# Another order of loads, splits and copies ahead of the first attention of a two-layer kernel

## The chip, the cores and the metric

One core of a Trainium2 chip runs the kernel. The metric is the device time of one execution in microseconds (us), given as the median of several runs. TensorE (PE) multiplies matrices, VectorE (DVE) and ScalarE (ACT) work element by element, GpSimd (POOL) does such work too, and SyncE (SP) does nothing but issue transfers and wait.

## The reference

Two cross-attention layers in a row, on `x` of shape (4, 1024, 320) with a context of 64 rows of 192 channels for each of the 4 batch elements. Cut to what matters:

```python
# layer 0: 20 heads of 16, all 64 context rows
q = x @ Wq; k = ctx @ Wk; v = ctx @ Wv
out = softmax(q k^T / 4) v            # per head
x = out @ Wo + bo + x
# layer 1: 8 heads of 40, 60 context rows, and a second path over the last 4 rows (tokens)
hs   = mha(x @ Wq, enc @ Wk, enc @ Wv)
ca   = mha(mha(ca_q1, x, x) @ Wq, tok @ Wk_ca, tok @ Wv_ca)
x = (hs + ca) @ Wout + b_out + x
```

## The kernel before

Everything is kept transposed: features on partitions (320 in three tiles of 128, 128 and 64), the 1024 queries of a batch element as two halves of 512 columns. Layer 0 of one half goes through these steps, whose names stand in the order table `START`:

- `split0`: x is split into a high part `XH` (rounded to the matmul's float32r, by ACT) and a low part (`XL`, and for the third feature tile rows 64 to 127 of `XH`).
- `project0` t = 0, 1, 2: the query projection, 8 matmuls each over `WqH`/`WqL` and `XH`/`XL`. The last four of t = 0 are the first to need the low part. The result is split again into `q0H` (ACT) and `q0L` (DVE).
- the **stack** `QS0`: for each of the 10 pairs of heads 32 feature rows of q high, q low, q high (segments of 32 partitions) and, in partitions 96 to 115, the softmax shift. In `START` the stack is made by way of DRAM: six stores into `scratch_Q`, then three loads of 640 KB; in the loop over the batch it is made on the chip by 30 copies of 64 KB.
- `keys`, `blocks0`: the context's keys (`kT`, six matmuls) are cut into masked blocks `KB0H` by POOL; through DRAM (`store_keys`, `load0`) they come back as `KTS`, from which POOL makes `KS0`.
- `maxima0` qt = 0 to 3 (scores for the row maxima, reduced by DVE into `nmax0`), `shift0` (the maxima are transposed, copied by ACT and spread by three transfers over the stack's rows 96 to 115).
- `attend0` parts 0 to 6: scores `sT` 0 to 9 over stack and `KS0`, exponentials by ACT, their sums, values, normalisation; then `output0` with `Wo0`.

Between these stand, in `START` alone, the products of the context (`context_keys`, `context_queries`, `context_values`, `values0_of`), which the later loop reads from DRAM: `store_context` writes them and counts on `stored`, and `context_done` waits for that. `hold` issues matmuls of 384 columns whose result nobody reads, `warm` such of 512 columns at the start.

Each engine runs its own part of the steps in the order of `START`, then a loop of three passes over `STEADY`, then `LAST`. The order is written out by hand in these tables; waits are semaphore counts. SP issues the loads in the order of `LOADS`: `load_first(0)`, `(1)`, `(2)` are the groups of `LOADS_OF`. PE's context products use four banks in turn, each with a wait until DVE has read the bank's last product (`fill_read`); layer 0 uses three banks, `R0`.

Of the kernel before, what the change touches and what calls it, by code (L numbers as in the profile page):

```python
# [188 lines left out]
START = [("warm",), ("clear",), ("load_first", 0), ("keys", 0), ("store_keys",), ("load_first", 1), ("split_query",), ("split0", 0, 0), ("load0", 0),  # L189
         ("blocks0", 0),  # L190
         ("project0", 0, 0, 0), ("project0", 0, 0, 1), ("project0", 0, 0, 2), ("values0_of", 0),
         ("tables", 0), ("split_weights", 0, "Wo0"), ("maxima0", 0, 0, 0), ("split0", 0, 1), ("keys", 1), ("maxima0", 0, 0, 1),
         ("context_keys",), ("hold", 0, 4), ("maxima0", 0, 0, 2), ("hold", 0, 3), ("maxima0", 0, 0, 3), ("hold", 0, 5), ("shift0", 0, 0), ("load_first", 2), ("tokens_split",),
         ("context_queries",), ("context_values", 0), ("attend0", 0, 0, 0), ("values0_of", 1), ("attend0", 0, 0, 1),
         ("context_values", 1), ("values0_of", 2), ("attend0", 0, 0, 2), ("context_values", 2), ("values0_of", 3),
         ("context_values", 3), ("store_context",), ("attend0", 0, 0, 3),
# [64 lines left out]
LOADS = (("keys", ("ctxD", "Wk0")), ("query", ("Wq0",)), ("x0", ("X",)), ("first", ("mKB0", "Wv0", "mV0", "ident", "bo0")),  # L261
         ("attend", ("ones0", "OH0", "E0", "Wo0")), ("x1", ("X",)), ("context", ("Wk1", "m8", "Wkca", "Wvca")),
         ("values", ("Wq1T", "Wv1", "mV1", "W2", "tok")),
         ("second", ("W1", "ones1", "mKB1", "mCAS", "OH1", "E1", "bo1", "EX")))
LOADS_OF = LOADS[0:6], LOADS[6:8], LOADS[8:]
# [4 lines left out]
def layers(nc, a, scr, out):  # L270

    with ExitStack() as ctx:
# [119 lines left out]
        keys_stored, stack_out, stack_here = sem("keys_stored"), sem("stack_out"), sem("stack_here")  # L392
# [45 lines left out]
        def half(s):  # L438
            return slice(s * HALF, (s + 1) * HALF)
# [32 lines left out]
        def _(sp):  # L472
# [34 lines left out]
            def project0(b, s, t):  # L507

                R0.wait_read(sp, b, "q", s, t)
                if isinstance(b, int):  # L510
# [8 lines left out]
                    sp.wait_ge(stack_out, s * 96 + 96)  # L519
# [75 lines left out]
        def _(pool):  # L595
# [78 lines left out]
            def split0(b, s):  # L674

# [11 lines left out]
        def _(act):  # L687

            def split_weights(i, k):
                if k == "Wo0":  # L690
                    act.wait_ge(here["attend"], here_all["attend"])
# [37 lines left out]
            def project0(b, s, t):  # L729
# [4 lines left out]
                nc.scalar.copy(q0H[:, t], R0.bank("q", s, t)[:]).then_inc(q0_hi, 1)  # L734

# [931 lines left out]
```

## Time and profile before

| | |
|---|---|
| median of 3 runs | 657.47 us (653.62 to 660.52) |
| the profiled execution | 658.34 us, span 656.7 us |
| PE busy | 603.2 us (92% of the span) |
| DVE / ACT / POOL busy | 359.9 / 294.2 / 97.0 us |
| DMA in the first two of 40 slices | 256 and 293 GB/s |

The profile shows one execution. PE's busy share is high throughout, so what matters is where it waits and at which clock it runs; the change touches the first 80 us alone (the rest of the instruction streams is the same), and the stretches there are read in the section after the next.

### The profile page before, as it was taken

Reading aid. Unit: us, or ns where it says so; the run is one execution under the profiler, and the core shown is the slowest. Engines: PE = TensorE matmul, PEld = TensorE weight load, DVE = VectorE, ACT = ScalarE, POOL = GpSimd, SP = SyncE. Lnnn points to the kernel's source line nnn. Section 1 sums busy time; section 2 is a strip of 40 time slices with the busy share of each in tenths; the row PEclk is TensorE's granted clock in tenths of the full one; section 3 lists DMA queues with packets and bytes.
Section 4 is the critical chain, followed back from the end, with each engine's and each line's share of the span. In section 5 each row is a group of like instructions: output and inputs, shape, how many; then the busy total and the mean of one; then the engine's idle time right before and its main releaser. Section 6 shows DMA issues by size and latency. Waiting matters only on the chain.

```text
span 656.7 us, 10764 instructions
## 1 busy us (share of the span) xinstructions
PE 603.2 (92%) x3772; PEld 422.8 (64%) x3772; DVE 359.9 (55%) x658; ACT 294.2 (45%) x587; POOL 97.0 (15%) x79
## 2 busy tenths in 40 slices
PE   6889999899999998999999998999999988999795
PEld 4766676576557765676557766676557766675474
DVE  4553572656773456356773456356773556367504
ACT  2312545543445546443445545443455545433261
POOL 4250440013022010023022010023022010000000
PEclk8887999999999999999999999999999999999998
DMA  8984664014300433014300333014300331000002
GB/s 256 293 175 126 200 195 96 1 44 125 83 1 1 102 96 119 1 46 125 83 1 5 97 112 103 1 46 132 76 1 7 99 111 51 1 12 1 1 1 80
DMA packets 35887, 51.05 MB, mean 78 GB/s; under 512 B 12467, under 2 KB 16995, under 8 KB 35840
## 3 DMA queue, kind: packets, MB, share of 16 engines
q1 hardware_dynamic: 34592, 45.65, 26.1%
q0 software_dynamic: 1248, 4.72, 2.2%
q8 instruction: 36, 0.59, 0.4%
q14 instruction: 11, 0.09, 0.0%
HBM read 21.78 MB, written 12.22 MB: 52 GB/s over the span
## 4 chain that ended last, share of the span: by engine, by line
PE 71%; DVE 12%; ACT 6%; issue 5%; DMA 4%; POOL 1%; SPq 0%; DVEq 0%; ACTq 0%; POOLq 0%
PE bank L1223 50%; PE bank L1448 7%; PE bank L1312 3%; PE bank L1156 2%; DMA QS<-nmaxT 2%; DVE nmax L985 2%; DMA X_sb<-in_xT 1%; PE bank L1171 1%; PE bank L1266 1%; ACT loaded_P L755 1%; DVE x1T L1134 1%; ACT recH L763 1%; DVE cmax L1090 1%; DVE nmax L1058 1%; DVE PO L1070 1%
## 5 line engine op out<-in xcount | busy, mean ns | idle before, releaser
L755 ACT ACTIVATE loaded_P<-bank 128x512 f32<-128x512 f32 x80 | 43.0, 600 | 51.6 <-PE bank L1223 51.6
L1090 DVE TENSOR_REDUCE cmax<-bank 128x1 f32<-128x512 f32 x96 | 59.9, 680 | 8.0 <-PE bank L1223 7.6
L844 ACT ACTIVATE PO<-bank 128x384 f32<-128x384 f32 x128 | 52.7, 508 | 25.6 <-PE bank L1223 25.3
L677 POOL TENSOR_TENSOR XL<-X_sb,XH 128x1024 fp32r<-128x1024 f32 x8 | 18.9, 2358 | 250.9 <-ACT XH L727 250.9
L985 DVE TENSOR_REDUCE nmax<-bank 128x8 f32<-128x512 f32 x64 | 40.6, 681 | 24.3 <-PE bank L1223 24.3
L1448 PE MATMUL bank<-PO,X1N_sb 128*64 128x192 f32 x512 | 48.5, 332 | 0.0
L1448 PEld LDWEIGHTS bank<-PO,X1N_sb 128*64 128x64 f32 x512 | 34.1, 136 | 11.5 <-issue 7.9
L1223 PE MATMUL bank<-GS_sb,CAS_sb 127*128 127x512 f32 x96 | 35.5, 436 | 1.7 <-DVE x1T L1083 0.2
L1223 PE MATMUL bank<-PO,V_sb 128*128 128x512 f32 x80 | 36.1, 597 | 0.5 <-DVE cmax L1090 0.5
L1223 PE MATMUL bank<-QS,KS_sb 116*128 116x512 f32 x80 | 29.2, 444 | 7.4 <-DMA QS<-nmaxT 2.9
L734 ACT CAST q0H<-bank 128x512 fp32r<-128x512 f32 x24 | 14.1, 587 | 48.7 <-PE bank L1223 48.7
L1037 DVE SCALAR_TENSOR_TENSOR X_sb<-bank,bo_sb,X_sb 128x512 f32<-128x512 f32 x24 | 18.0, 750 | 31.1 <-PE bank L1223 31.0
L1050 DVE TENSOR_TENSOR q1L<-bank,q1H 128x512 fp32r<-128x512 f32 x24 | 16.6, 692 | 33.3 <-ACT q1H L796 33.3
L1223 PE MATMUL bank<-CAS_sb,GS_sb 128*128 128x384 f32 x128 | 31.6, 359 | 0.8 <-DMA CAS_sb<-cmaxT 0.3
L815 ACT ACTIVATE PO<-bank 128x512 f32<-128x512 f32 x32 | 19.1, 597 | 26.2 <-PE bank L1223 26.2
L1223 PE MATMUL bank<-XH,Wq0H 128*128 128x512 f32 x72 | 26.2, 419 | 4.5 <-issue 4.5
L763 ACT ACTIVATE recH<-rec,group_rows 128x128 fp32r<-128x128 f32 x64 | 20.4, 392 | 21.6 <-DVE rec L1064 20.6
L796 ACT CAST q1H<-bank 128x512 fp32r<-128x512 f32 x24 | 14.2, 591 | 34.7 <-PE bank L1223 34.7
L1223 PE MATMUL bank<-q0H,Wo0H 128*128 128x512 f32 x72 | 25.5, 409 | 3.0 <-ACT q0H L777 2.6
L1223 PEld LDWEIGHTS bank<-CAS_sb,GS_sb 128*128 128x128 f32 x128 | 22.3, 188 | 8.7 <-ACT PO L844 4.0
L668 POOL TENSOR_TENSOR CAS_sb<-TOK_sb,mCAS_sb 96x1536 fp32r<-96x1536 f32 x4 | 11.0, 2749 | 110.0 <-PE bank L1223 109.9
L976 DVE TENSOR_TENSOR q0L<-bank,q0H 128x512 fp32r<-128x512 f32 x16 | 11.0, 691 | 29.7 <-ACT q0H L734 29.7
(178 smaller groups left out, 1309.0 us busy)
## 6 DMA issues: line engine op xcount, KB each, us to landing
QS<-q0H SPq DMA_DIRECT2D x132, 64.0 KB, 2.0
X_sb<-in_xT POOLq DMA_DIRECT2D x6, 768.0 KB, 6.0
out_T<-x1T SPq DMA_DIRECT2D x8, 512.0 KB, 3.3
QS<-scratch_Q SPq DMA_DIRECT2D x6, 640.0 KB, 9.1
QS<-q0L SPq DMA_DIRECT2D x48, 64.0 KB, 2.0
X_sb<-in_xT SPq DMA_DIRECT2D x2, 768.0 KB, 9.0
QS<-nmaxT SPq DMA_DIRECT2D x8, 160.0 KB
scratch_V<-early_V SPq DMA_DIRECT2D x1, 1280.0 KB, 6.9
```

The costliest lines, as they stand in the source:

```text
L677: nc.gpsimd.tensor_tensor(XL[:], X[:, 0:2, half(s)], XH[:, 0:2].bitcast(F32), ALU.subtract)\
L755: R0.read(nc.scalar.activation(P0[:, i], R0.bank("sT", s, i)[:], ACT.Exp, scale=SCALE0), "sT", s, i)
L763: nc.scalar.activation(recH[:, c], rec[:], ACT.Copy, scale=group_rows[:, c:c + 1]).then_inc(rec_hi, 1)
L815: R1.read(nc.scalar.activation(P1[:, p], R1.bank("sT", s, p)[:], ACT.Exp, scale=SCALE1), "sT", s, p)
L844: R1.read(nc.scalar.activation(PCA[:, n % CSLOTS], R1.bank("csT", p, kt)[:, 0:PC], ACT.Exp, scale=SCALE1), "csT", p, kt)
L985: R0.read(nc.vector.tensor_reduce(nmax0[:, qt, 8 * t:8 * t + 8], R0.bank("max", s, qt, t)[:].rearrange("p (h k) -> p h k", k=NK), axis=AX. ...
L1037: R0.read(nc.vector.scalar_tensor_tensor(x, R0.bank("wo", s, t)[:], bo0[:, t:t + 1], x, ALU.add, ALU.add), "wo", s, t)
L1050: R1.read(nc.vector.tensor_tensor(q1L[:, t], R1.bank("q", s, i)[:], q1H[:, t].bitcast(F32), ALU.subtract), "q", s, i)
L1090: R1.read(nc.vector.tensor_reduce(cmax2[:, m, s:s + 1], R1.bank("cmax", m, s)[:], axis=AX.X, op=ALU.max), "cmax", m, s)
L1223: last = nc.tensor.matmul(ring.bank(*name)[0:rows, 0:cols], lhsT, rhs, start=(i == 0), stop=(i == len(parts) - 1))
L1312: last = nc.tensor.matmul(sums0[32 * c:32 * c + 32, 0:P], OH0[:, p], P0[:, p, P * c:P * c + P], start=(p == 0), stop=(p == PAIRS0 - 1))
L1448: last = nc.tensor.matmul(sums1[64 * i:64 * i + 64, 0:C], X1N[:, kt, head:head + 64], PCA[:, n % CSLOTS, C * i:C * i + C], start=(kt == 0) ...
```

## The change

- Loads: `Wq0` and x's first half come first, then the context and its key weights. All context weights follow in the same part. `bo0`, `Wo0` and x's second half move into the last part, which SP issues behind the three transfers of `shift0`.
- The first half's projection t = 0 stands ahead of the `keys` products; `WqL` and the low part of x's first half are made by DVE, which had the first already; POOL no longer makes this low part.
- The first half's stack is made by 30 copies on the chip: 20 issued by SP, 10 (the third segment) by ACT in the new step `third_rows`. The second half's stack still goes by way of `scratch_Q`.
- `warm` has 26 matmuls for 16; around the two halves of `context_keys` PE has 5 + 8 `hold` matmuls for 4.
- ACT and POOL split `Wo0` behind `store_context`, and x's second half behind `attend0` part 3.

```diff
-START = [("warm",), ("clear",), ("load_first", 0), ("keys", 0), ("store_keys",), ("load_first", 1), ("split_query",), ("split0", 0, 0), ("load0", 0),
...
+START = [("warm",), ("clear",), ("load_first", 0), ("split_query",), ("split0", 0, 0), ("project0", 0, 0, 0), ("keys", 0), ("store_keys",),
+         ("blocks0", 0), ("project0", 0, 0, 1), ("project0", 0, 0, 2), ("third_rows",), ("load0", 0), ("values0_of", 0),
...
+LOADS = (("query", ("Wq0",)), ("x0", ("X",)), ("keys", ("ctxD", "Wk0")), ("first", ("mKB0", "Wv0", "mV0", "ident")),
+         ("context", ("Wk1", "m8", "Wkca", "Wvca")), ("attend", ("ones0", "OH0", "E0")),
+         ("values", ("Wq1T", "Wv1", "mV1", "W2", "tok")), ("output", ("bo0", "Wo0")), ("x1", ("X",)),
          ("second", ("W1", "ones1", "mKB1", "mCAS", "OH1", "E1", "bo1", "EX")))
-LOADS_OF = LOADS[0:6], LOADS[6:8], LOADS[8:]
+LOADS_OF = LOADS[0:7], LOADS[7:]
...
             def project0(b, s, t):
 
                 R0.wait_read(sp, b, "q", s, t)
-                if isinstance(b, int):
+                if isinstance(b, int) and s:
...
                     for seg, x in zip(SEG, (q0H[r, t], lo, q0H[r, t])):
+                        if isinstance(b, int) and seg is SEG[2]:
+
+                            continue
                         sp.dma_start(QS0[seg, p].bitcast(F32), x.bitcast(F32)).then_inc(stack_here, 16)
...
+            def third_rows():
+                for t in range(3):
+                    act.wait_ge(q0_hi, t + 1)
+                    for j, p in enumerate(pairs_of(t)):
+                        act.dma_start(QS0[SEG[2], p].bitcast(F32), q0H[32 * j:32 * j + 32, t].bitcast(F32))\
+                            .then_inc(third_here, 16)
...
+            def split0(b, s):
+                if isinstance(b, int) and b + s == 0:
+                    dve.wait_ge(x_hi, 1)
+                    nc.vector.tensor_tensor(XL[:], X[:, 0:2, half(0)], XH[:, 0:2].bitcast(F32), ALU.subtract)\
+                        .then_inc(x_lo, 1)
+                    nc.vector.tensor_tensor(XH[64:P, 2], X[64:P, 2, half(0)], XH[64:P, 2].bitcast(F32), ALU.subtract)\
+                        .then_inc(x_lo, 1)
...
             def output0(b, s, t):
+                if isinstance(b, int) and b + s + t == 0:
+                    dve.wait_ge(here["output"], here_all["output"])
```

On PE the place is the first projection, before and then now. `early_ctxD,early_Wk` are the key products, `XH,Wq0H` the projection, `early_Wv` the first value product; PE's row ahead of the first shown is the last of `warm`.

```order
3 L1156 MATMUL bank<-early_ctxD,early_Wk 128x256 [waits here_keys]
4 L1156 MATMUL bank<-early_ctxD,early_Wk 128x256 x5
5 L1223 MATMUL bank<-XH,Wq0H 128x512 [waits l0_bank0_read,x_hi,query_split]
6 L1223 MATMUL bank<-XH,Wq0H 128x512
7 L1223 MATMUL bank<-XH,Wq0L 128x512 [waits query_split]
8 L1223 MATMUL bank<-XH,Wq0L 128x512
9 L1223 MATMUL bank<-XH,Wq0L 128x512 [waits x_lo]
10 L1223 MATMUL bank<-XH,Wq0H 128x512
11 L1223 MATMUL bank<-XL,Wq0H 128x512 x2
12 L1223 MATMUL bank<-XH,Wq0H 128x512 [waits l0_bank1_read]
```

```order
3 L1244 MATMUL bank<-XH,Wq0H 128x512 [waits l0_bank0_read,x_hi,query_split]
4 L1244 MATMUL bank<-XH,Wq0H 128x512
5 L1244 MATMUL bank<-XH,Wq0L 128x512 [waits query_split]
6 L1244 MATMUL bank<-XH,Wq0L 128x512
7 L1244 MATMUL bank<-XH,Wq0L 128x512 [waits x_lo]
8 L1244 MATMUL bank<-XH,Wq0H 128x512
9 L1244 MATMUL bank<-XL,Wq0H 128x512 x2
10 L1178 MATMUL bank<-early_ctxD,early_Wk 128x256 [waits here_keys]
11 L1178 MATMUL bank<-early_ctxD,early_Wk 128x256 x5
12 L1244 MATMUL bank<-XH,Wq0H 128x512 [waits l0_bank1_read]
```

The six key products moved from ahead of the projection to between its first and second tile.

On SP the place is from the key loads to the shift; in the first fence the stack by way of DRAM ahead of the shift, in the second the shift with the moved loads behind it.

```order
38 L515 DMA scratch_Q<-q0H 64x512
39 L521 DMA QS<-scratch_Q 32x10x512 [waits stack_out]
40 L521 DMA QS<-scratch_Q 32x10x512 x2
41 L534 DMA QS<-nmaxT 20x2x512 [waits shift_ready]
42 L534 DMA QS<-nmaxT 20x3x512
43 L534 DMA QS<-nmaxT 20x4x512
44 L487 DMA loaded_W<-in_W 128x1104
```

```order
45 L505 DMA KTS<-scratch_KT 32x2x64
46 L505 DMA KTS<-scratch_KT 32x4x64 x2
47 L505 DMA KTS<-scratch_KT 32x2x64
48 L537 DMA QS<-nmaxT 20x2x512 [waits shift_ready]
49 L537 DMA QS<-nmaxT 20x3x512
50 L537 DMA QS<-nmaxT 20x4x512
51 L487 DMA bo_sb<-in_bo 128x3
52 L487 DMA loaded_Wo<-in_Wo 128x1152
53 L482 DMA X_sb<-in_xT 128x3x512
54 L487 DMA loaded_W<-in_W 128x1104
```

The three large loads out of `scratch_Q` are gone from ahead of the shift; the 20 copies `QS<-q0H` and `QS<-q0L` now stand ahead of the nine `KTS` loads, and `bo0`, `Wo0` and x's second half behind the shift.

## Rows read from the trace of the kernel before

**Rows 1.** Windows: length, busy PE, PEld, DVE, ACT, POOL; PE clock, DMA share, GB/s.

```profile
0.00:9.60 9.60, 8.00 (x28) 6.27 (x28) 5.91 (x17) 2.44 (x2) 4.88 (x6) 1.00 0.69 218
9.60:14.00 4.40, 0.00 (x0) 0.00 (x0) 2.15 (x4) 1.47 (x1) 0.00 (x0) 0.73 1.09 254
...
17.80:25.20 7.40, 7.40 (x24) 5.78 (x24) 1.40 (x3) 1.78 (x4) 3.22 (x6) 0.73 1.06 293
...
35.50:39.40 3.90, 3.90 (x15) 3.36 (x14) 3.17 (x5) 0.00 (x0) 3.90 (x2) 0.56 0.62 148
39.40:45.70 6.30, 6.30 (x37) 4.30 (x36) 2.63 (x9) 1.89 (x3) 1.89 (x2) 1.00 1.07 212
45.70:50.80 5.10, 2.09 (x6) 1.15 (x6) 0.98 (x2) 1.68 (x3) 0.00 (x0) 0.84 1.08 156
50.80:56.00 5.20, 5.20 (x12) 3.38 (x11) 0.49 (x1) 1.68 (x3) 0.00 (x0) 0.50 0.43 149
```

**Rows 2.** The chain that ended last, first 100 us: start, length, what.

```profile
3.19 9.27 DMA X_sb<-in_xT
...
42.12 7.88 DMA QS<-nmaxT
...
50.84 2.13 PE bank L1156 x4
```

**Rows 3.** Timeline, start of the program: start, busy, engine, line, what [idle before].

```profile
6.84 2.75 PE L1156 MATMUL bank<-early_ctxD,early_Wk 96*128 96x256 f32 x12
...
8.28 1.15 ACT L700 CAST Wq0H<-loaded_Wq 128x1152 fp32r<-128x1152 f32 x1 [6.12 <-DMA loaded_Wq<-in_Wq]
...
8.44 0.42 DVE L910 TENSOR_TENSOR early_kT0L<-bank,early_kT0H 128x256 fp32r<-128x256 f32 x1
...
12.48 1.47 ACT L727 CAST XH<-X_sb 128x1536 fp32r<-128x1536 f32 x1 [3.06 <-DMA X_sb<-in_xT]
...
16.47 1.26 POOL L680 TENSOR_TENSOR XH<-X_sb,XH 64x512 fp32r<-64x512 f32 x1
...
18.52 2.85 POOL L640 TENSOR_TENSOR KB0H_sb<-early_kT0H,mKB_sb 128x512 fp32r<-128x512 f32 x3
...
25.91 0.49 DVE L921 TENSOR_TENSOR V_sb<-bank,early_mV 128x320 f32<-128x320 f32 x1
```

**Rows 4.** Timeline, the same subtraction on DVE, in the layers' later steps.

```profile
75.31 0.69 DVE L1032 TENSOR_TENSOR q0H<-loaded_P,q0H 64x512 fp32r<-64x512 f32 x1
...
83.44 1.22 DVE L1042 TENSOR_TENSOR X1L<-X_sb,X1H 128x1024 fp32r<-128x1024 f32 x1 [1.70 <-ACT X1H L783]
```

**Rows 5.** Timeline, DVE from the second maxima to the shift.

```profile
35.55 1.29 DVE L985 TENSOR_REDUCE nmax<-bank 128x8 f32<-128x512 f32 x2 [0.74 <-PE bank L1223]
...
37.36 1.29 DVE L985 TENSOR_REDUCE nmax<-bank 128x8 f32<-128x512 f32 x2 [0.52 <-PE bank L1223]
...
39.37 1.05 PE L1266 MATMUL bank<-ident_sb,nmax 128*20 128x128 f32 x8
```

**Rows 6.** Timeline: SP's key rows, stack, context stores, and POOL's `KS0`.

```profile
20.35 4.25 SPq L505 DMA_DIRECT2D KTS<-scratch_KT  x9
...
32.66 2.32 POOL L644 TENSOR_TENSOR KS_sb<-KTS,mKS 96x1280 fp32r<-96x1280 f32 x1 [11.28 <-DMA KTS<-scratch_KT]
...
36.01 1.33 SPq L521 DMA_DIRECT2D QS<-scratch_Q  x3
...
47.83 7.14 SPq L541 DMA_DIRECT2D scratch_KT<-early_kT1H  x1
...
77.74 0.62 SPq L559 DMA_DIRECT2D KT<-scratch_KT  x1
```

**Rows 7.** Copies of the stack on the chip, by tile: ns min/median/max, first and last start.

```profile
L529 SPq DMA_DIRECT2D QS<-q0H x22: 507/590/592, 150.8 to 169.8; - x22
```

**Rows 8.** The loop's shift: SP's issue, and PE's scores that wait for it.

```profile
171.51 2.54 SPq L534 DMA_DIRECT2D QS<-nmaxT  x3
...
175.31 0.49 PE L1223 MATMUL bank<-QS,KS_sb 116*128 116x512 f32 x1 [0.47 <-DMA QS<-nmaxT]
```

More of the change, by code:

```diff
@@ L186, in names_of @@
             yield name
-START = [("warm",), ("clear",), ("load_first", 0), ("keys", 0), ("store_keys",), ("load_first", 1), ("split_query",), ("split0", 0, 0), ("load0", 0),
[L190 to L193, printed above, removed]
+START = [("warm",), ("clear",), ("load_first", 0), ("split_query",), ("split0", 0, 0), ("project0", 0, 0, 0), ("keys", 0), ("store_keys",),
+         ("blocks0", 0), ("project0", 0, 0, 1), ("project0", 0, 0, 2), ("third_rows",), ("load0", 0), ("values0_of", 0),
+         ("tables", 0), ("maxima0", 0, 0, 0), ("keys", 1), ("maxima0", 0, 0, 1),
+         ("context_keys", 0), ("hold", 0, 5), ("context_keys", 1), ("hold", 0, 8), ("maxima0", 0, 0, 2), ("hold", 0, 3), ("maxima0", 0, 0, 3), ("hold", 0, 5), ("shift0", 0, 0), ("load_first", 1), ("tokens_split",),
          ("context_queries",), ("context_values", 0), ("attend0", 0, 0, 0), ("values0_of", 1), ("attend0", 0, 0, 1),
          ("context_values", 1), ("values0_of", 2), ("attend0", 0, 0, 2), ("context_values", 2), ("values0_of", 3),
-         ("context_values", 3), ("store_context",), ("attend0", 0, 0, 3),
[1 row of a table added]
          ("split_weights", 1, "W2"), ("attend0", 0, 0, 4),
@@ L391, in layers @@
         STORES = 16 * (2 + 4 + B)
-        keys_stored, stack_out, stack_here = sem("keys_stored"), sem("stack_out"), sem("stack_here")
+        keys_stored, stack_out, stack_here, third_here = (
+            sem(k) for k in ("keys_stored", "stack_out", "stack_here", "third_here"))
         shift_here = [sem(f"shift_here{i}") for i in range(3)]
@@ L690, in split_weights @@
                 if k == "Wo0":
-                    act.wait_ge(here["attend"], here_all["attend"])
+                    act.wait_ge(here["output"], here_all["output"])
                 elif k == "W1":
@@ L917, in split_query @@
                     .then_inc(query_split, 1)
+            def split0(b, s):
+                if isinstance(b, int) and b + s == 0:
+                    dve.wait_ge(x_hi, 1)
[3 more added lines that the diff above has]
+                        .then_inc(x_lo, 1)
             def values0_of(b):
@@ L1134, in final @@
                     R1.read(nc.vector.tensor_tensor(x, R1.bank("fin", s, t)[0:r], x, ALU.add), "fin", s, t)
-            run(dve, {"clear": clear, "keys": keys, "split_query": split_query, "values0_of": values0_of,
+            run(dve, {"clear": clear, "keys": keys, "split_query": split_query, "split0": split0, "values0_of": values0_of,
                       "context_keys": context_keys, "tokens_split": tokens_split, "context_queries": context_queries,
@@ L1164, in warm @@
                 pe.wait_ge(warm_ready, 1)
-                for _ in range(16):
+                for _ in range(26):
                     nc.tensor.matmul(sums0[:], recH[:, 0], recH[:].rearrange("p c q -> p (c q)"), start=True, stop=True)
@@ L1184, in values0_of, with context_keys @@
                 fill(P, F, [(raw["ctxD"][:, k, b, :], raw["Wv0"][:, k, :]) for k in range(2)])
-            def context_keys():
-                for name in ("Wkca", "Wvca"):
-                    for t in range(3):
-                        fill(ROWS1[t], B * T, [(raw[name][:, k, TILE1 * t:TILE1 * t + ROWS1[t]], toks[k])
-                                               for k in range(2)])
+            def context_keys(i):
+                name = ("Wkca", "Wvca")[i]
+                for t in range(3):
+                    fill(ROWS1[t], B * T, [(raw[name][:, k, TILE1 * t:TILE1 * t + ROWS1[t]], toks[k]) for k in range(2)])
             def context_queries():
```

39 lines of the change are left out of this document (19 added, 20 removed), and 1 row of the table START.

## The prediction

> **What bounds the kernel now.** I read the windows of the first 66 us, then the chain that ended last, then the timelines around its long pieces. The rest of the program is the same in both kernels, so only what this stretch gives back counts. The windows [rows 1] show four places where PE either waits or runs at half its clock. From 9.6 to 14 us it does nothing while the DMA engines are full (share 1.09), and the granted clock falls; over 17.8 to 25.2 it averages 0.73 (part of it at 1.2 GHz, the rest at 2.4). From 35.5 to 39.4 it is 0.56. From 45.7 to 50.8 PE works 2.09 of 5.10 us. From 50.8 to 56.0 PE is always busy, at a clock of 0.50. The chain [rows 2] says what is waited for: x's first half (issued 3.19, landed 12.46), then PE work, then the shift's transfer (7.88 us, landed 50.0).
>
> **Loads and the first projection.** x's first half now stands behind 576 KB of `Wq0` alone; the context and its key weights, 672 KB or 0.69 MB, go behind it. At the 218 to 254 GB/s of [rows 1] they took 2.7 to 3.2 us, so x lands at about 9.35 for 12.46. Bounds: the issue alone moves up by two issues of about half a us each, so x could land as late as 11.5; clearing all that was moved beside it would bring it below 8.5. `Wq0` lands about 2 us earlier as well; its cast (1.15, [rows 3]) is over long before x. ACT's cast of x takes 1.47 [rows 3], to 10.85. The low part is the same subtraction that DVE does later in 1.22 and 0.69 [rows 4], where POOL had taken 3.8 with gaps (from the cast's end at 13.95 to 17.74, [rows 3]). So the low part is there at 12.85 for 17.74: 4.9 us earlier. POOL is idle then; DVE has done `WqL` before x lands. Cover for `warm`: its ten more matmuls, at the rate of the key products which they replace there (2.75 us for 12, [rows 3]), end at about 9.3, so they delay nothing.
>
> Now the price: the key products, 2.75 us in PE's idle time before, stand on the path between t = 0 and t = 1. PE has a gap from 9.3 to 10.9 and one from 11.8 to 12.85. Before, a gap of 4.4 us brought the clock down [rows 1]; I take it that these two do as well, and that it is back after about as long as before (about 4 us of steady work), at 17. Then t = 0 ends at 15.0, the keys at 18.9 (some of them at half rate), t = 1 and 2 at 22.7 (16 matmuls, 3.7 us), the value product at 23.8. POOL's key blocks are a new wait in the same place: DVE splits the keys until 19.9 (six instructions of 0.42, [rows 3], behind t = 0's low part), POOL copies its mask (0.7, the gap from 17.74 to 18.52) and multiplies for 2.85 [rows 3], to 23.55. The first maxima need both, so POOL is 0.25 us off being the bound. What stays: DVE begins the value product's masking at 24.15 for 25.91 [rows 3], **a gain of 1.8**. If x lands at 11.5 it is -0.4; if the clock doesn't fall, 4.1.
>
> **Maxima.** From there DVE is the bound until 34.8, unchanged in its work; then it waited 0.74 and 0.52 us for PE at half clock [rows 5]. PE's new `hold` matmuls (5 and 8 of about 0.2 us) fill the wait for DVE in the middle and end at about 32.75, ahead of DVE's 33.05, so they cost nothing unless the clock is low; then eight of them take 3.1 us and push the maxima by 1.5. I take the clock as high and keep 0.1 to 0.3 us of waiting: **a gain of 1.0** (0 to 1.3). The shift's transposes start at 36.6 for 39.37 [rows 5].
>
> **Stack and shift.** Before, PE came to the first scores at 45.7, 6.35 us behind the start of the shift's transposes, and waited: the three `scratch_Q` loads were issued at 36.01 [rows 6], moved 1.97 MB at 212 GB/s [rows 1], and the shift's transfers ran behind and beside them, with the next loads coming after. The fourth score ended at 50.8. Now the stack's copies are issued from 16.5 (t = 0's low part) on. Each takes SP 0.59 us [rows 7]: 8, then the two key stores, then 8 and 4 more, which ends at 29.2. Behind them are queued nine `KTS` loads (4.25 us of issue, [rows 6]), to 33.5, and POOL's last product (2.32, [rows 6]) for `KS0`; with the 2 to 3 us that such transfers take in a queue that is empty, `KS0` is done at 38 to 39. ACT's ten copies have no row, since ACT issues none before. Bound them by SP's quickest and slowest issues: 0.44 each (the `scratch_Q` loads, [rows 6]) and 0.85 (the shift's, [rows 8]), from 23 to 27.4 or 31.5. I take SP's 0.59, as the queue is emptying; behind them wait only `tables` (1.8 us), then the shift's copy at 37.7. All of that ends ahead of the 42.95 at which PE comes to the scores (36.6 + 6.35). In the loop, where the stack is made in this way, the shift's second transfer was there 3.8 us after the first was issued (171.51 to 175.31, [rows 8]); that makes 42.1 here. So PE goes through four scores in 1.35 us, to 44.3, where before it took from 45.7 to 50.8: **a gain of 3.8** (2 if the shift takes 2 us more).
>
> The Trainium skill, SBUF — State Buffer, section "The DMA setup-cost knee", speaks against this part: it wants few large transfers, since each pays about 2 us, and gives 64 KiB ones about 138 GB/s. As an estimate by that page the 30 copies would take 14.2 us, for the 11.8 that SP's 20 issues take by [rows 7]; both end before 33, and the sum is the same only because nobody waits for the stack before 42.95.
>
> **The clock behind it.** From 50.8 to 56.0 PE worked without a gap at 0.50 [rows 1], after the waits for the stack. With those gone PE has had no gap since 28 us and should stay at 2.4 GHz: 5.2 us of work become 2.6. Next in line there is DVE, busy 0.49 of these 5.2 us, and ACT with 1.68; neither fills 2.6. **A gain of 2.6** (0 to 2.6).
>
> **What moved behind.** ACT's cast of x's second half (1.47) and POOL's split of it now lie at the end of the scores. ACT has 2.3 us there between the last exponential and the first value copy, and puts 2.5 in: **a loss of 0.2**. `Wo0` is needed by ACT at about 51 and x's second half at 58; issued at 41.5 and 42, 1.4 MB at 212 GB/s are there at 48.5. POOL's `Wo0L` and `XL` follow in idle time.
>
> **Sum.** 1.8 + 1.0 + 3.8 + 2.6 - 0.2 = 9.0 us off the profiled execution's 658.34: **649.3**. By the median (657.47) it would be 648.5; the three runs differ by 7, so this difference says nothing. Taking all low ends together the gain is 1.2 (657.1), all high ends 11.6 (646.7).
>
> **The rivals.** (a) The clock doesn't fall in the first projection: the two gaps are 1.6 and 1.05 us, where the one before was 4.4. Then the first term is 4.1: **647.0**.
>
> (b) x is there much earlier, since the DMA engines could be faster with nothing else ahead. If x were there at 7.0, when ACT's cast of `Wq0` ends, the low part would follow at 10.5, PE would have no gap worth the name, and DVE would reach the masking at 19.3: a first term of 6.6 and **644.5**. Against it: between 0 and 9.6 us, with the engines at full share for two thirds, 218 GB/s were moved [rows 1]. The same page of the Trainium skill ("The DMA setup-cost knee") gives 2 us and 436 GB/s for a large transfer, by which, as an estimate, `Wq0` and x would be there at about 7; no row of this trace comes to such a rate over a whole load.
>
> (c) x lands at 11.5, as only the issue moves: the other loads interleave with it anyway. For it: x took 9.27 us [rows 2], which is more than the bytes ahead of it explain. **651.5**.
>
> (d) The clock is not won: it stays low where it is low now, in the maxima and in the stretch from 50.8. Then the second and fourth terms go: **652.9**.
>
> (e) The change doesn't do what it says: the stack is there, but the scores wait for `KS0`, since `KTS` is now issued 13 us later, behind the copies. If its loads take the 8 us that they took here (issued to 24.6, POOL started at 32.66, [rows 6]), `KS0` is done at 44; PE waits 1.2, and the clock may fall behind it: **651 to 653**.
>
> (f) Slower: what was moved behind the shift delays `stored`. Behind the shift stand 3.7 MB (`Wo0` 576 KB, x 768, the last group 1,212, key and token stores 1,056), then 2.5 MB of value stores. ACT's `X1H` waits for `stored` and for `output0`, and starts at 81.9 (DVE's 83.44 less a cast, [rows 4]); `stored` came at 77.7 [rows 6]. In my forecast it is needed at 72.9 and comes at about 69 to 70. At the lowest rate of a busy stretch, 148 GB/s [rows 1], and with SP blocked at the first key store for 7.14 us again [rows 6], it comes at 41 + 25 + 7 + 17 = 90. From 72.9 on each us counts in full, from 81.9 on the kernel is slower than before: 17 lost less 9 won is **666**. Against it: 2.3 MB of the 3.7 were issued behind the shift before as well, and `stored` still came 4 us ahead of its use.
>
> **Chances.** Forecast 0.40; (a) 0.17; (b) 0.06; (c) 0.10; (d) 0.16; (e) 0.06; (f) 0.05. The range from 645 to 656 leaves out (f) and most of (b), and holds both ends of the terms but for the last us. A measurement of this kernel tells about 1% (6.6 us) from no change: the forecast is faster by more, but near enough that a tenth of it counts as the same; (a) and (b) are faster, (c) is on the line; (d) and most of (e) are within. That makes faster 0.64, same 0.31, slower 0.05.
>
> **What would show it.** In the profile after: x landed by 9.4 and the low part on DVE in 1.9 us; the masking of the first values at about 24; DVE without idle time ahead of the last four maxima; no wait of PE at the first four scores of layer 0, and a granted clock of 1.00 from 28 us on; `KT` out of scratch issued ahead of 72.9. The prediction is wrong if PE waits at the key blocks beyond 24, if `hold` meets a low clock, or if the kernel from `output0` on takes longer than before.

## The result

The changed kernel takes **664.65 us** (median of 4 runs, 662.55 to 670.93), the kernel before, run beside it, 657.54 (653.62 to 660.52): a ratio of 1.0132, with a 95% interval of 1.0096 to 1.0168. It is 7 us slower, where 649.3 was forecast. The profiled execution took 665.49 with a span of 663.8, against 658.34 and 656.7 before; the two spans differ by 7.1, and this is what has to be found.

### The profile page after: what moved, and what is told of

The parts are those of the page before. It is cut to its first block, busy times and chain, and to the rows that moved or that the text cites. A ratio compares the mean times of both kernels' runs of the same rounds, so it can differ in the third digit from the quotient of the medians.

```text
span 663.8 us, 10824 instructions
## 1 busy us (share of the span) xinstructions
PE 606.0 (91%) x3791; PEld 425.8 (64%) x3791; DVE 365.5 (55%) x660; ACT 294.1 (44%) x587; POOL 93.7 (14%) x77
## 4 chain that ended last, share of the span: by engine, by line
PE 72%; DVE 13%; issue 6%; ACT 5%; DMA 2%; DVEq 0%; SPq 0%; ACTq 0%
PE bank L1244 51%; PE bank L1470 7%; PE bank L1178 3%; PE bank L1334 3%; DVE nmax L1005 2%; DMA QS<-nmaxT 2%; DVE recL L1028 1%; PE bank L1287 1%; DVE x1T L1156 1%; PE bank L1188 1%; PE bank L1193 1%; DVE cmax L1112 1%; ACT recH L775 1%; DVE PO L1092 1%; PE bank L1381 1%
## 5 line engine op out<-in xcount | busy, mean ns | idle before, releaser
L682 POOL TENSOR_TENSOR XL<-X_sb,XH 128x1024 fp32r<-128x1024 f32 x7 | 16.5, 2362 | 254.1 <-ACT XH L732 254.1
L1470 PEld LDWEIGHTS bank<-PO,X1N_sb 128*64 128x64 f32 x512 | 34.1, 136 | 11.5 <-issue 7.9
L1244 PE MATMUL bank<-X1H,W1H 128*128 128x512 f32 x72 | 25.4, 408 | 6.1 <-issue 5.7
L1028 DVE SCALAR_TENSOR_TENSOR recL<-rec,group_rows,recH 128x128 fp32r<-128x128 f32 x64 | 23.9, 428 | 9.5 <-ACT recH L775 9.4
## 6 DMA issues: line engine op xcount, KB each, us to landing
QS<-scratch_Q SPq DMA_DIRECT2D x3, 640.0 KB, 10.6
```

The costliest lines, as they stand in the source:

```text
L1028: nc.vector.scalar_tensor_tensor(recL[:, c], rec[:], group_rows[:, c:c + 1], recH[:, c].bitcast(F32), ALU.mult, ALU.subtract).then_inc(rec ...
L1244: last = nc.tensor.matmul(ring.bank(*name)[0:rows, 0:cols], lhsT, rhs, start=(i == 0), stop=(i == len(parts) - 1))
L1470: last = nc.tensor.matmul(sums1[64 * i:64 * i + 64, 0:C], X1N[:, kt, head:head + 64], PCA[:, n % CSLOTS, C * i:C * i + C], start=(kt == 0) ...
```

## The profile after: won early, lost late

The windows of the changed kernel over the stretches of [rows 1] (length, then busy time of PE, PEld, DVE, ACT, POOL, then PE's clock, DMA share, GB/s):

```profile
0.00:9.60 9.60, 7.75 (x26) 5.94 (x26) 5.72 (x14) 2.44 (x2) 4.88 (x6) 1.00 0.59 176
9.60:14.00 4.40, 0.33 (x1) 0.36 (x2) 0.40 (x1) 1.47 (x1) 0.00 (x0) 0.74 1.08 224
...
17.80:25.20 7.40, 7.40 (x32) 5.95 (x31) 3.94 (x9) 1.73 (x3) 3.08 (x6) 0.95 1.05 257
...
35.50:39.40 3.90, 3.38 (x22) 2.49 (x22) 2.30 (x4) 0.40 (x1) 0.00 (x0) 1.00 0.38 101
39.40:45.70 6.30, 5.74 (x29) 3.58 (x28) 3.60 (x11) 2.23 (x5) 2.63 (x1) 1.00 0.49 114
45.70:50.80 5.10, 5.09 (x20) 3.54 (x21) 1.84 (x7) 2.42 (x5) 0.00 (x0) 1.00 0.89 280
50.80:56.00 5.20, 5.20 (x21) 3.58 (x20) 3.24 (x11) 2.12 (x3) 1.97 (x1) 1.00 0.48 158
```

From 35.5 to 56 the stretches are as forecast: the clock is 1.00 where it was 0.56 and 0.50, and from 45.7 to 50.8 PE works all the time. But PE's idle stretch from 9.6 to 14 is still there. Its cause is in the timeline of the first 26 us (start, busy, engine, line, what [idle before]):

```profile
2.23 0.71 SPq L482 DMA_DIRECT2D X_sb<-in_xT  x1
...
12.10 1.47 ACT L732 CAST XH<-X_sb 128x1536 fp32r<-128x1536 f32 x1 [5.71 <-DMA X_sb<-in_xT]
...
13.60 1.23 DVE L934 TENSOR_TENSOR XL<-X_sb,XH 128x1024 fp32r<-128x1024 f32 x1 [5.39 <-ACT XH L732]
14.86 0.69 DVE L936 TENSOR_TENSOR XH<-X_sb,XH 64x512 fp32r<-64x512 f32 x1
...
22.49 2.86 POOL L643 TENSOR_TENSOR KB0H_sb<-early_kT0H,mKB_sb 128x512 fp32r<-128x512 f32 x3
...
25.87 0.49 DVE L941 TENSOR_TENSOR V_sb<-bank,early_mV 128x320 f32<-128x320 f32 x1
```

x was issued 0.96 us earlier than before and landed 0.4 us earlier, at 12.08. The masking of the first values starts at 25.87; it was 25.91 [rows 3]. So the first term gave nothing. The next ones did; PE's timeline from the shift on:

```profile
37.85 1.05 PE L1287 MATMUL bank<-ident_sb,nmax 128*20 128x128 f32 x8 [0.42 <-DVE nmax L1013]
...
44.46 0.94 PE L1244 MATMUL bank<-QS,KS_sb 116*128 116x512 f32 x3 [0.26 <-issue]
...
63.95 0.50 PE L1244 MATMUL bank<-recH,E_sb 128*128 128x512 f32 x1 [0.16 <-ACT recH L775]
67.70 0.80 PE L1244 MATMUL bank<-recL,E_sb 128*128 128x512 f32 x1 [3.25 <-DVE recL L1028]
...
72.56 0.91 PE L1244 MATMUL bank<-q0H,Wo0H 128*128 128x512 f32 x2
```

The shift's transposes start 1.5 us earlier than in [rows 5], and the first reciprocal product at 63.95 where it was 71.17: the kernel is 7.2 us ahead there. Right behind it PE waits 3.25 us for DVE's `recL`. Before, the four copies took 1.14 us together, and the first output product came at 74.82:

```profile
70.39 1.14 DVE L1008 SCALAR_TENSOR_TENSOR recL<-rec,group_rows,recH 128x128 fp32r<-128x128 f32 x4 [0.93 <-ACT recH L763]
...
74.82 0.70 PE L1223 MATMUL bank<-q0H,Wo0H 128*128 128x512 f32 x2 [0.41 <-issue]
```

Now DVE's four copies (all copies of line 1028 in this stretch: ns min/median/max, first and last start) ran beside what POOL does there:

```profile
L1028 DVE SCALAR_TENSOR_TENSOR recL<-rec,group_rows,recH x4: 338/1009/2356, 63.2 to 67.3; 128x128 fp32r<-128x128 f32 x4
```

```profile
61.22 2.38 POOL L682 TENSOR_TENSOR XL<-X_sb,XH 128x1024 fp32r<-128x1024 f32 x1 [4.57 <-ACT XH L732]
63.69 1.27 POOL L685 TENSOR_TENSOR XH<-X_sb,XH 64x512 fp32r<-64x512 f32 x1
65.03 2.20 POOL L608 TENSOR_TENSOR W2L<-loaded_W,W2H 128x960 fp32r<-128x960 f32 x1
```

They took 4.48 us for 1.14. The first three ended at 63.76, 65.11 and 67.38, each some 0.15 us behind the end of one of these three POOL instructions (63.61, 64.95, 67.24); the fourth, with POOL idle, took 0.34. PE's next products then ran at half clock (0.43 us from one start to the next for 0.23). That leaves 2.3 us of the 7.2 at the first output product (72.56 for 74.82). SP's stores of the context are the next thing; the last of them must have landed before `KT` is issued from scratch:

```profile
61.28 3.69 SPq L549 DMA_DIRECT2D scratch_VW<-early_VW  x1
65.01 2.66 SPq L550 DMA_DIRECT2D scratch_V<-early_V  x1
...
77.64 0.62 SPq L562 DMA_DIRECT2D KT<-scratch_KT  x1
```

Before, the same two stores held SP for 0.34 and 0.94 us. They began 6 us earlier now, yet `KT` comes at 77.64, as at 77.74 [rows 6]. The late stores cost nothing by themselves here: up to 105 us the lead stays at 2.3 to 2.4. At 123 the changed kernel is 2.1 us ahead, and 0.6 at 145; between these PE's granted clock is 0.66 over 123 to 128, where before it was 1.00. Of the runs below some show such a dip between 100 and 144 (granted clock 0.96 over the whole stretch), a2 and, without any of the change, b1 among them, and others, a1 and a4, don't; I don't put it down to the change.

Then comes what nobody looked for. PE's timeline at the end of the first pass of its loop, before and after, and the clock behind it (window, length, busy PE, clock, DMA share, GB/s):

```profile
285.07 0.86 PE L1223 MATMUL bank<-q1L,W2H 128*64 128x512 f32 x3
285.76 0.63 PE L1223 MATMUL bank<-X1H,W1H 128*128 128x512 f32 x2
```

```profile
284.84 0.86 PE L1244 MATMUL bank<-q1L,W2H 128*64 128x512 f32 x3
288.76 1.01 PE L1244 MATMUL bank<-X1H,W1H 128*128 128x512 f32 x2 [3.05 <-issue]
```

```profile
288.00:290.00 2.00, 1.24 (x4) 0.55 0.11 25
290.00:292.00 2.00, 2.00 (x7) 0.59 0.00 0
```

`q1L,W2H` is the last product of a pass, `X1H,W1H` the first of the next. Between them PE now waits 3.05 us for nothing that the profile shows ("issue"), and runs at the lower of its two levels, 1.2 GHz, for most of the next 4 us; before, one followed on the other. The same wait stands at 440.18 (2.63 us), without the low clock behind it. By the first transpose of `x1T` in the next pass the kernel is 4.3 us behind (295.64 for 291.33), a pass later 7.1 (445.74 for 438.65), and that is the whole loss: 0.2 ahead at 250, then 4.5 and 2.8 lost at two back edges. Not one line of the loop had changed.

## Experiments: the loop's place in PE's stream

Each experiment is timed beside the kernel before. The traces hold a record of each of PE's instructions, those of its sequencer included (a matmul is two, its weight load and itself), and so its place in the stream. A pass of the loop has 1948, and the loop begins 39 instructions later in the changed kernel: ten warm-up and nine hold matmuls, and one wait.

**b1**, the kernel before with 39 instructions that do nothing:

```diff
+            def pad():
+                for _ in range(78):
+                    pe.wait_ge(warm_ready, 1)
-... ("load_first", 1), ("split_query",), ("split0", 0, 0), ...
+... ("load_first", 1), ("split_query",), ("pad",), ("split0", 0, 0), ...
```

> The kernel before, with 78 waits on a semaphore that is long up put into TensorE's program ahead of the step that splits the query weights (the compiler packs them two to an instruction, so 39 instructions more). Nothing else changes: the loop of the passes only starts 39 instructions further on in TensorE's stream, as it does in the changed kernel. Theory P (position): the two stalls that the changed kernel's TensorE has at the back edge of its loop (3.05 us near 286, about 2.6 near 436, none before) come from where the loop lies in the instruction stream. Then this kernel shows a gap of 2.5 to 3.1 us between the last instruction of a pass and the first of the next, a granted clock near 0.55 right behind it, and is 5 to 7.5 us slower than before (about 663 to 665). Theory T (timing: the stall comes from waits or from transfers that now stand elsewhere in time): no gap at the back edge, and the time within 1 us of before (656.5 to 658.5).

665.25 us for 658.32: ratio 1.0135 (1.0073 to 1.0197). The kernel before, with nothing of the change in it, is as slow as the changed one. Its back edge:

```profile
284.10 0.86 PE L1227 MATMUL bank<-q1L,W2H 128*64 128x512 f32 x3
287.58 0.63 PE L1227 MATMUL bank<-X1H,W1H 128*128 128x512 f32 x2 [2.62 <-issue]
```

The next gap is 2.69. The clock doesn't fall behind these, so that part of the expectation missed; theory T is out. By the profiled executions the two back edges cost 5.7 us, which is the surer number: the difference of the medians, 6.9, is uncertain by several us.

**a1**, the second half's split moved off the reciprocals:

```diff
-("split_weights", 0, "Wo0"), ("attend0", 0, 0, 3), ("split0", 0, 1),
+("split_weights", 0, "Wo0"), ("split0", 0, 1), ("attend0", 0, 0, 3),
```

> The changed kernel with the second half's split (three instructions of GpSimd on x and W2, 5.85 us) moved ahead of the fourth tile of sums, away from VectorE's four reciprocal copies. Theory C (contention of GpSimd's reads with VectorE's two-input copies from SBUF): the four copies take 1.1 to 1.3 us together where they took 4.49, TensorE's wait of 3.2 us in front of the transposed output goes, and the gain at the first output product is 5.5 to 6.5 us where it was 3.3; whole kernel 2 to 3 us faster than the changed one (about 662), if the new place of the split collides with nothing. Rival (the copies are slow for another reason, such as the data or PSUM banks): they take 4 to 4.6 us again and the time stays at 664 to 665. Both: the stalls at the loop's back edge stay, unless they depend on time, in which case they move or shrink.

662.41 us, ratio 1.0076 (1.0041 to 1.0111), 2.2 below the changed kernel. POOL was done with `W2L` at 63.31, the four copies took their usual time, and PE's wait is no longer there: the first output product comes at 67.88, 6.9 us ahead, somewhat more than expected. Theory C holds:

```profile
L1028 DVE SCALAR_TENSOR_TENSOR recL<-rec,group_rows,recH x4: 347/348/352, 63.4 to 64.2; 128x128 fp32r<-128x128 f32 x4
```

The gaps at the back edge stay (3.13 and 2.35).

**a2**, fewer warm-up matmuls (the loop now begins 1 instruction behind its old place), and **a4**, both edits:

```diff
-                for _ in range(26):
+                for _ in range(7):
```

> The changed kernel with 7 warm-up matmuls where it has 26, which puts the loop of the passes in TensorE's stream at one instruction beyond its place in the kernel before. Theory P: no gap at the back edge, and 6 to 7.5 us faster than the changed kernel (657 to 659), less what a colder start costs (0 to 1.5 us, if the first projection runs at the lower clock for longer). Theory T: the gaps of 3.05 and 2.6 us stay, and the time is 664 to 666.

> Both edits in one: the second half's split ahead of the fourth tile of sums, and 7 warm-up matmuls. If theory P and theory C both hold, 8 to 10 us faster than the changed kernel and 1 to 3 us faster than the one before (654.5 to 656.5). If only P holds 657 to 659; if only C, about 662; if neither, 664 to 665.

a2: 657.66, ratio 0.9996 (0.9972 to 1.0019), 7.0 below the changed kernel, with no gap:

```profile
282.93 0.87 PE L1244 MATMUL bank<-q1L,W2H 128*64 128x512 f32 x3
283.66 0.73 PE L1244 MATMUL bank<-X1H,W1H 128*128 128x512 f32 x2
```

a4: 655.15, ratio 0.9958 (0.9934 to 0.9983). Both causes hold, and they add up (9.5 below the changed kernel, for 7.0 and 2.2).

**c1** and **c3** ask what about the place matters:

```diff
c1 (changed kernel)
-("split_query",), ("split0", 0, 0)
+("split_query",), ("pad",), ("split0", 0, 0)        # 434 waits, 217 instructions
c3 (kernel before)
-("hold", 0, 4), ("token_scores", 0)
+("pad", 0), ("hold", 0, 4), ("token_scores", 0)     # 78 waits, 39 instructions
```

> The changed kernel with 434 waits on a semaphore that is long up, packed two to an instruction: 217 instructions more ahead of TensorE's loop, in its idle time before the first projection. The loop stands 256 instructions behind its place in the kernel before, where the changed kernel's stands 39 behind. Theory P1 (what counts is the place within pieces of the stream that repeat every 256 instructions, as the instruction queue's 16 KB packets suggest at 64 bytes an instruction): no gap at the back edge, 5 to 7 us faster than the changed kernel (658 to 660 plus what the waits themselves cost, up to 3 us). Theory P2 (every instruction further on costs, or the loop must only begin below some place): the gaps of 3.05 and 2.6 us stay and the time is 664 to 668.

> The kernel before with 78 waits on a semaphore that is long up (39 instructions) inside TensorE's loop, ahead of the hold matmuls that follow the tokens. The loop begins where it does in the kernel before and ends 39 instructions later, which is where the changed kernel's loop ends. The waits cost 0.5 to 2 us a pass where they stand. Theory E (the place of the loop's end decides): gaps of 2.5 to 3.1 us at the back edge, 5 to 8 us slower than before. Theory S (the place of the loop's beginning decides): no gap at the back edge, and slower only by the waits themselves (1 to 5 us).

c1 took 672.32, and its waits cost far more than the 3 us that I allowed: PE's first projection starts at 28.87 for 13.67, 15.2 us later. With 15.2 taken off, 657 is left, and there is no gap at either back edge. So the count of 256 matters, not the distance. c3 took 676.78, 18.6 above the kernel before. A pass takes 153.75 us for 147.31; of these 6.4 us the waits hold PE for 3.72, and behind them the granted clock is 0.50 (239 to 247). Its back edges have no gap, though the loop ends where the changed kernel's does: the beginning decides.

**p10, p20, p100, p200** and then **e2, e1** move the beginning: the first four are a4 with 10, 20, 100 and 200 instructions of waits (`range(20)` to `range(400)`) in the same place, the last two the changed kernel with `range(22)` and `range(30)` in `warm`.

> The kernel with both mended edits (loop at one instruction behind its place in the kernel before, no gap at the back edge) and 10 instructions of waiting on a semaphore that is long up, in TensorE's idle time before the first projection; the loop then begins 11 instructions behind its place in the kernel before. First of four places: 11, 21, 101 and 201 behind; 39 behind had gaps of 2.6 to 3.1 us, 256 behind had none, and a loop that only ended 39 later had none. Theory S1 (what counts is how many instructions are left between the loop's beginning and the next multiple of 256: few left means that the next piece is needed before it can be there): small or no gap here, growing with 21, 39, 101 and 201 behind, in all four. Theory S2 (a narrow unlucky place around 39): no gap here nor at 101 and 201. Theory S3 (a narrow lucky place at 0 and 1, a gap everywhere else): the full gap of 2.6 to 3.1 here and at all places. No gap: 654 to 656.5; full gap: 660 to 663.

> As the first of the four, with 20 instructions: the loop begins 21 behind its place in the kernel before, and its end now lies just behind a multiple of 256 if the count starts at the engine's first instruction. S1: a gap of 0 to 3 us, above that of 11 behind. S2: none. S3: 2.6 to 3.1. If the place of the loop's end counts after all, this is the first of the places with a gap.

> As the first of the four, with 100 instructions (some 7 us, which the idle time of 9 us covers): the loop begins 101 behind its place in the kernel before. S1: a gap of 3 us or more. S2: none, 654 to 657. S3: 2.6 to 3.1.

> As the first of the four, with 200 instructions (some 14 us, 4 to 6 of them beyond the idle time, so that the start is later by as much): the loop begins 201 behind its place in the kernel before. S1: the largest gap of the four. S2: none. S3: 2.6 to 3.1. The verdict is read from the gap at the back edge, not from the time.

> The changed kernel with 22 warm-up matmuls: eight instructions fewer, the loop begins 31 behind its place in the kernel before. Theory D: eight to ten instructions of the loop, about four matmuls or 0.9 us of work, lie ahead of the next piece, so a gap of 1.9 to 2.3 us, behind about four matmuls of the new pass and not ahead of its first; 659.5 to 663. Theory N: the gap ahead of the first matmul, or none.

> The changed kernel with 30 warm-up matmuls for 26, nothing else: eight instructions more, the loop begins 47 behind its place in the kernel before. At 39 behind the gap (3.05 us) lay ahead of the first matmul of the pass, at 21 behind it lay behind nine matmuls of it and was 0.95 us; so a piece of the stream begins about at the loop's first instruction at 39 behind. Theory D (a back edge fetches the piece with the loop's beginning and then the next one, about 3.1 us later; the gap is 3.1 us less the work that lies between the loop's beginning and the next piece): at 47 behind the loop begins some eight instructions inside a piece and has nearly all of it ahead, so no gap, and four matmuls MORE make the kernel 6 to 8 us faster, 657 to 659. Theory N (an unlucky stretch of places around 39, wider than that, or the time since the last fetch): a gap of 2 to 3 us, 663 to 665.

| loop begins behind its old place by | kernels | gap at the 1st, 2nd back edge | where |
|---|---|---|---|
| 0, 1 | before, a2, a4 | none | |
| 11 | p10, 654.54 us | none | |
| 21 | p20, 657.76 | 0.95, 0.25 | behind 9 matmuls of the pass |
| 31 | e2, 665.18 | 2.08, 1.86 | behind 4 matmuls |
| 39 | changed kernel, a1, b1 | 3.05, 2.63; 3.13, 2.35; 2.62, 2.69 | ahead of the first |
| 47 | e1, 660.17 | none | |
| 101, 201 | p100, 655.89; p200, 664.44 | none | |
| 256 | c1 | none | |

The place of the gap says most. p20 and e2 at the first back edge:

```profile
286.44 0.40 PE L1248 MATMUL bank<-X1H,W1H 128*128 128x512 f32 x1
287.79 0.50 PE L1248 MATMUL bank<-X1H,W1H 128*128 128x512 f32 x1 [0.95 <-issue]
```

```profile
286.88 0.63 PE L1244 MATMUL bank<-X1H,W1H 128*128 128x512 f32 x2
287.34 0.63 PE L1244 MATMUL bank<-X1H,W1L 128*128 128x512 f32 x2
290.05 0.51 PE L1244 MATMUL bank<-X1H,W1L 128*128 128x512 f32 x1 [2.08 <-issue]
```

Nine matmuls are 18 instructions, four are 8, and by the trace three register instructions stand among the first of a pass: 21 + 3 + 18 = 42 and 31 + 3 + 8 = 42. In the changed kernel two of these three and the first weight load come ahead of the gap: 39 + 3 = 42. All three kinds of gap lie at the same place in the stream, 42 behind the old beginning, where a new piece of 256 instructions starts; the changed kernel's loop begins three instructions ahead of it.

The trace shows how the pieces come: the instruction queue's 36 transfers carry 0.59 MB, 16 KB each. In the changed kernel PE's sequencer takes the branch at 281.49, when PE has 4.2 us of the old pass's matmuls before it, and the transfers start at 282.66, 286.28 and 292.54; in the kernel before the branch is at 281.70, the transfers at 282.85, 285.94 and 289.85. Each of the ten gaps ends 2.2 to 2.8 us behind the start of the second transfer (at the first back edge 286.28 and 288.76; in p20 284.97 and 287.79, in e2 287.41 and 290.05), and 6.6 to 7.4 us behind the branch. I take the first to bring the piece with the loop's beginning, while PE still works off the old pass, and the second the next piece, some 3 us later; what of the loop lies ahead of that piece has to last for these 3 us. Which transfer brings what isn't shown, but e1 fits: its loop begins five instructions behind the boundary, and the third transfer near the branch is gone (282.52 and 285.67, then 309.78; 34 in all).

At 0.233 us a matmul (0.70 for three in the rows above), nine leave 3.1 - 2.1 = 1.0 us of gap (0.95 measured), four 2.2 (2.08), fourteen (p10) none, none at all 3.1 (3.05 and 3.13). None of S1 to S3 fits the first four runs: S1 had the mechanism but put the boundary elsewhere, S2 leaves p20 out, S3 all four. Theory D, formed on them, gave e2's gap and its place ahead, and both came out. N is out with e1, in which four more matmuls that compute nothing removed both gaps. Its 660.17 is 1 us above what I expected: in its profiled execution PE waited 2.22 us at the first scores for `KS0`. e2's time is 2 us above its range; in its profiled execution a stretch of low clock from 476.5 on took 1.6 us.

The Trainium skill, page "Runtime: NRT & Kernel Launch", section "Instruction fetch mechanics", says that instructions come in blocks of 16 KiB, 256 of them, fetched ahead in sequence, and that a taken branch to a page outside the window forces a fetch before execution can go on. The blocks agree with the runs above. The stall doesn't follow from the branch alone: at seven of the ten places tried the branch cost nothing, as the fetch was over before PE's queued work was.

## Experiments: x, the stack, the stores

**d1** is a4 with x alone ahead:

```diff
                 for group, names in LOADS_OF[part]:
+                    if group == "keys":
+                        sp.wait_ge(here["x0"], here_all["x0"])
```

> Both mended edits (second half's split early, 7 warm-up matmuls), and SyncE waits until x's first half has landed before it issues the context and everything behind it. Theory I (x came at 12.07 for the forecast 9.35 because the loads behind it share the DMA engines with it from the start): x lands at 7.5 to 9.5, the first projection starts 2.5 to 4 us earlier, but the context lands 4 to 5 us after x, at 12 to 14, so the key products may wait up to 1 us. Whole kernel 0.5 to 2.5 us faster than the one with both edits. Theory F (x's own transfer takes 9 to 10 us, whatever is beside it): x lands at 11.5 to 12, the context only at 16, and the whole is 2 to 4 us slower than with both edits.

```profile
8.21 1.47 ACT L734 CAST XH<-X_sb 128x1536 fp32r<-128x1536 f32 x1 [1.75 <-DMA X_sb<-in_xT]
```

x landed at 8.2 (9.1 in e3, which has the same edit). In the profiled executions of the twelve kernels that have the change's order of loads it landed at 10.6 to 13.1, 12.08 in the changed kernel and 13.1 in a4. **653.55 us, ratio 0.9935 (0.9907 to 0.9963)**, the fastest version, 4.6 us below the kernel before and 1.6 below a4, whose interval overlaps with this one. Theory I holds for the landing. The first output product comes 10.9 us earlier than before (63.91 for 74.82), 7.9 are left at 137.

**d3** is a4 with the first half's stack through scratch again (in SP's `project0` the condition `isinstance(b, int)` without `and s`, no `third_rows`, the old waits in `attend0`):

> Both mended edits, but the first half's stack through scratch as in the kernel before (six stores, then three loads), the rest of the change as it is. Theory K (the stack on chip is what gives the gain at the scores): TensorE waits 3 to 5 us in front of or among the first four scores and its clock falls behind them, 3 to 6 us slower than with both edits (658 to 661). Theory L (the gain comes from the loads that stand behind the shift now, so the DMA engines are free): the wait stays under 1.5 us and the time within 1 us of both edits.

659.90, ratio 1.0037 (1.0013 to 1.0061), 4.75 above a4. The scores wait longer than K said:

```profile
51.54 2.31 PE L1241 MATMUL bank<-QS,KS_sb 116*128 116x512 f32 x4 [7.41 <-issue]
```

**e3** is d1 with `Wo0` and x's second half issued ahead of the stack's copies:

```diff
-LOADS_OF = LOADS[0:7], LOADS[7:]
+LOADS_OF = LOADS[0:9], LOADS[9:]
```

> The kernel with x alone ahead, with the output weights and x's second half (1.34 MB) issued at the end of the first group, ahead of the stack's copies, where the change had put them behind the first shift. Theory G (the stores of the context run late because these loads stand in front of them: SyncE's stores blocked for 3.7, 2.8 and 6.5 us, the last landed at 73.5, which is what ScalarE's next cast waited for): the stores block SyncE for 2 to 4 us less, the cast of x for the second layer starts 2 to 4 us earlier, and the kernel is 1 to 3 us faster than with x alone, unless the shift waits. Theory H (the 1.34 MB in front of the stack's copies, 5 to 6 us at 212 to 254 GB/s, delay stack, key blocks and shift more than they give): TensorE waits 2 to 5 us at the first scores, and the kernel is 0 to 3 us slower than with x alone.

656.96, ratio 1.0002 (0.9974 to 1.0031), 3.4 above d1. `KTS` was issued 5.4 us later than in d1 and PE waited for it (theory H); the stores were quicker (G), but they weren't what ended last. PE at the first scores and SP's stores in e3, then ACT's cast for the second layer in d1, which did wait for the stores:

```profile
45.95 2.31 PE L1246 MATMUL bank<-QS,KS_sb 116*128 116x512 f32 x4 [5.46 <-issue]
```

```profile
63.65 0.49 SPq L551 DMA_DIRECT2D scratch_VW<-early_VW  x1
64.18 1.87 SPq L552 DMA_DIRECT2D scratch_V<-early_V  x1
```

```profile
73.52 1.48 ACT L797 CAST X1H<-X_sb 128x1536 fp32r<-128x1536 f32 x1 [6.50 <-DMA scratch_A<-early_A]
```

So the place that the change gave these loads is the better one. The price, late stores, is real in d1, whose cast waits for `stored`: 1.0 us of its lead goes near 90, where PE waits for what that cast made (another 0.6 by 109, whose cause is open).

## Why the prediction was wrong

- **Loads and the first projection**, +1.8: nothing came. The step "x now stands behind 576 KB of `Wq0` alone" failed. Loads issued behind x shared the DMA engines with it: alone it needed 6.0 us from issue (6.9 in e3), with them 9.8. That is rival (c): x landed at 12.08 here and at 11.8 in the middle of the twelve executions with this order, for its 11.5. The price on the path was right (keys 3.09 for 2.75 and the low part in 1.92).
- **Maxima**, +1.0: 1.5, just above the upper end of its range (1.3). `hold` met the high clock.
- **Stack and shift**, +3.8: the first scores began at 44.46 and the fourth ended at 46.17 for 50.84, 4.7 ahead where the three terms together had said 6.5, so this step gave 3.1. PE came to the scores at 44.20, 6.35 us behind the start of the transposes, as the prediction said of its own. Of the missing 0.6, 0.26 is a wait ahead of the first score and 0.31 the fourth score's wait for ACT to read a bank, a wait that the sum left out. Rival (e) was near: `KTS` was issued at 35.77, not 29.2, since the stack's copies started late with x, and `KS0` was done at 44.14, just ahead of PE. In other runs it was later (a4 46.7, with a wait of 1.68). ACT's ten copies, which had no row, took 0.71 us each. d3 confirms the part as a whole, at 4.75 us for the 6.4 of this term and the next.
- **The clock behind it**, +2.6: 2.5 (7.2 ahead when the sums begin, 58.89 for 66.05).
- **What moved behind**, -0.2: -5.0 up to the first output product, 3.9 of them in the wait and the rest at the low clock behind it. The failed sentence is "POOL's `Wo0L` and `XL` follow in idle time". POOL was idle there; DVE was not, and its `recL` has two operands in SBUF while POOL reads SBUF. a1 shows it. The Trainium skill, page "SBUF — State Buffer", section "Who interferes with whom", states this rule: a DVE instruction with two SBUF inputs contends with a GpSimd instruction that reads SBUF, and the shared ports are an exclusive lock. The trace agrees: 4.48 us for 1.14, and three of the copies end right behind a POOL instruction.
- **"The rest of the program is the same in both kernels, so only what this stretch gives back counts"**: the sentence on which the sum stood, and the one that cost most, 7.3 us. The text of the loop is the same, its place in the stream isn't. `warm` and `hold` were costed at nothing by their time; their 38 instructions had a price of another kind. b1 puts it at 6.9 us on the kernel before, a2 at 7.0 on the changed one, by medians that are uncertain by several us; by the leads in the profiled executions it is 5.7 in b1 and 7.3 in the changed kernel.
- **The rivals**: none had this mechanism. (f) gave a time of 666 that is near, for a reason that isn't the one: `stored` came at 77.7, not 90, although SP's stores were held up as it says. (The low end of the sum, 1.2, counts 1.8 for the third term, where its text says 2; it changes nothing.)

The account: 7.2 won by 59 us, 5.0 lost at the reciprocals, 2.0 trickled away to 250 us (1.5 of them in the clock's dip), 7.3 lost at the back edges: 7.1 slower. Taken together, the edits of the change are worth having: without the back edge's price and the contention 3.2 us (a4), and with x alone ahead 4.6 (d1), near half of the forecast. Of the single edits only the stack was taken back by itself (d3); what the others are worth one by one isn't shown.

What stays open: why the second gap is mostly shorter than the first (2.63, 2.35, 1.86, 0.25; the second transfer followed the first in 2.96 us for 3.62 in the changed kernel, 3.05 for 3.34 in a1), why the clock fell behind the changed kernel's first gap and not behind its second, nor behind those of a1, b1, e2 and p20, and why the clock dips behind the waits at the reciprocals in some runs (after, a2, b1, and d1, where 0.81 over 118 to 123 takes 1.5 us of the lead) and not in others.

## What to carry to other kernels

An engine's instructions have a place as well as a duration: when something is added or taken away ahead of a loop, look at the first instruction behind its back edge, and if there is a wait that nothing explains, move the loop by a few instructions (eight more were enough here) before judging the change. Work that moves into an engine's idle time is free only if the engine beside it doesn't share its way into memory at that moment. And a load has the bandwidth for itself only if nothing is issued behind it until it has landed: issued first with others behind it, x landed 0.4 us earlier than before, and alone 4.3 (3.4 in e3).

## What the runs showed of the hardware

- A loop's back edge on PE cost 0 to 3.13 us by the place of the loop's beginning within 256 instructions: full at one place, falling to nothing over at most 28 instructions ahead of it, and nothing eight instructions past it (ten places tried, one execution of each profiled). The place of the loop's end had no effect.
- Waits that are already satisfied kept PE idle for 90 to 95 ns an instruction: 19.43 us for 217 in c1, 18.54 for 200 in p200, 3.72 for 39 inside c3's loop.
- DVE's copy of 128x128 with two SBUF operands took 348 ns alone and up to 2356 beside POOL, ending some 0.15 us behind POOL's instruction.
- x's first half, 768 KB: 6.0 and 6.9 us from issue to landing behind one load of 576 KB, 8.4 to 10.9 in twelve kernels with further loads issued behind it (12 of them before it landed in the changed kernel).
- The granted clock doesn't tell all of PE's rate. In a2 (seven warm-up matmuls, idle from 4.95 to 13.51) it reads 1.00 over the first 25 us, but the first projection still took 1.19 us for two matmuls and 1.74 for three, where three take 0.86 later; in the changed kernel the same stretch reads 0.50 and took about as long (13.67 to 17.68, for 13.51 to 17.11).
